# Attention scores turned round: table ids down the partitions, 512 tokens wide, and the maximum from a table

**Trace summary.** How to read it: one execution, slowest core, us unless ns; L and a number is a source line. 1 busy time by engine, 2 the same in 40 slices (tenths; PEclk the granted TensorE clock), 3 DMA queues, 4 the chain that set the end, 5 groups by cost and what they waited for, 6 DMA issues and landing times.

```text
span 575.1 us, 14307 instructions
## 1 busy us (share of the span) xinstructions
PE 514.5 (89%) x3878; PEld 417.5 (73%) x3878; DVE 451.3 (78%) x1543; ACT 337.7 (59%) x877; POOL 353.7 (62%) x540
## 2 busy tenths in 40 slices
PE   1984899989898989989898989899998989898985
PEld 0621888878787878878787878788787888786851
DVE  6965587898888886878789877878788878788653
ACT  2164487757575756657575746566576757475620
POOL 4232477767676766767576756667676747676731
PEclk9998599999999988989899979999899979899887
DMA  8914030313131312213131313122231313131010
GB/s 242 368 24 103 9 74 19 95 55 92 48 101 36 94 52 62 66 49 91 42 91 55 91 36 82 60 67 64 59 86 41 87 54 92 36 86 62 20 56 36
DMA packets 53785, 42.93 MB, mean 75 GB/s; under 512 B 11602, under 2 KB 44370, under 8 KB 53634
## 3 DMA queue, kind: packets, MB, share of 16 engines
q1 hardware_dynamic: 51010, 34.01, 21.1%
q0 software_dynamic: 2752, 8.65, 5.5%
HBM read 16.35 MB, written 8.73 MB: 44 GB/s over the span
## 4 chain that ended last, share of the span: by engine, by line
PE 66%; DVE 19%; issue 6%; SPq 3%; POOL 2%; DMA 1%; ACT 1%; DVEq 0%; POOLq 0%; ACTq 0%
PE tl L986 18%; PE av L960 11%; PE ring L941 8%; DVE mask_now L712 7%; PE av L964 6%; PE sc L926 6%; PE tl L969 6%; PE ring L896 5%; PE ring L942 3%; DVE sc L738 2%; DVE wv L820 2%; DVE wv L786 2%; SPq L307 2%; DVE st L792 1%; PE av L872 1%
## 5 line engine op out<-in xcount | busy, mean ns | idle before, releaser
L417 POOL TENSOR_TENSOR WC<-W,count_now 128x384 f32<-128x384 f32 x192 | 174.2, 907 | 125.0 <-ACT W L537 101.8
L738 DVE CUSTOM_DVE_ANT_0 sc<-sc,mask_now,down 128x168 f32<-128x168 f32 x512 | 176.3, 396 | 82.1 <-PE sc L926 81.5
L537 ACT ACTIVATE W<-sc,nb 128x168 f32<-128x168 f32 x512 | 172.9, 416 | 79.2 <-DVE nb L738 75.7
L986 PE MATMUL tl<-ids_row,oh_sum 128*128 128x512 f16 x640 | 192.7, 386 | 1.7 <-DVE oh_sum L812 1.4
L960 PEld LDWEIGHTS av<-v_a,WT 128*128 128x128 f32 x1024 | 157.4, 203 | 12.7 <-ACT WT L520 1.3
L960 PE MATMUL av<-v_a,WT 128*128 128x33 f32 x1024 | 150.8, 255 | 0.9 <-DMA v_rest<-v_b 0.9
L520 ACT COPY WT<-ring 128x512 f32<-128x512 f32 x192 | 109.4, 570 | 44.4 <-PE ring L942 43.3
L941 PE MATMUL ring<-ident,WC 128*128 128x128 f32 x512 | 94.1, 288 | 0.3 <-ACT WT L520 0.2
L986 PEld LDWEIGHTS tl<-ids_row,oh_sum 128*128 128x128 f16 x640 | 70.7, 120 | 21.5 <-issue 3.5
L926 PE MATMUL sc<-kstack,q 128*128 128x168 f16 x512 | 73.0, 248 | 7.9 <-DMA q<-qx 6.9
L419 POOL TENSOR_TENSOR WC<-W,count_now 128x120 f32<-128x120 f32 x192 | 80.0, 417 | 0.0
(11 more groups left out here) (109 smaller groups left out, 531.0 us busy)
## 6 DMA issues: line engine op xcount, KB each, us to landing
q<-qx SPq DMA_DIRECT2D x256, 64.0 KB, 2.1
out<-wv SPq DMA_DIRECT2D x32, 256.0 KB, 2.0
ids_row<-ids SPq DMA_DIRECT2D x1, 2048.0 KB, 9.9
wk<-wk_t SPq DMA_DIRECT2D x1, 1024.0 KB, 8.5
wq<-wq_t SPq DMA_DIRECT2D x1, 1024.0 KB, 12.4
wv<-wv_t SPq DMA_DIRECT2D x1, 1024.0 KB, 15.3
wp<-wp_t SPq DMA_DIRECT2D x1, 1024.0 KB, 12.5
wf<-wf_t SPq DMA_DIRECT2D x1, 1024.0 KB, 14.6
```

The lines of the kernel that those rows point to most:

```text
L417: nc.gpsimd.tensor_tensor(wide, w[:, :, 0:P], c[:, :, 0:P].to_broadcast([P, n, P]), ALU.mult).then_inc(s_weighted, 1)
L537: ex = nc.scalar.activation(W[:, j % NW, a, :], sc[j % 2][:, a * T:a * T + T], ACT.Exp, bias=nb[:, j % 4, a:a + 1], scale=-1.0)
L738: mx = nc.vector.tensor_tensor_reduce(scored, scored, m, down[:, 0:1], -NEG, ALU.add, ALU.min, nb[:, j % 4, a:a + 1])
L986: mm = nc.tensor.matmul(tl[s][:], a[:, s, c, :], b[:, c, :], start=(i == 0), stop=(i == len(passes) - 1))
```

**Timings so far.**

| | before |
|---|---|
| median of 3 runs | 578.72 us (573.04 to 581.82) |
| the profiled execution's time (its span) | 575.1 us |
| TensorE (PE) busy | 514.5 us, 89% |
| weight loads (PEld) busy, overlapping PE | 417.5 us, 73% |
| VectorE (DVE) busy | 451.3 us, 78% |
| ScalarE (ACT) busy | 337.7 us, 59% |
| GpSimd (POOL) busy | 353.7 us, 62% |
| chain that ended last, by engine | PE 66%, DVE 19%, issue 6%, SPq 3%, POOL 2% |

**Reference program.**

```python
h = softmax(catid_time_matrix, axis=1)[x]              # x: (4, 1024) ids, table 168 x 512
q, k, v = (layernorm(h) @ W.T for W in (Wq, Wk, Wv))   # 16 heads of 32
scores = einsum('bhqd,bhkd->bhqk', q, k) / sqrt(32)
attn = softmax(where(causal, -inf, scores))
h = h + (attn @ v) @ Wp.T
w_t = clip(round(weight / (mean(abs(weight)) + 1e-10)), -1, 1) * mean(abs(weight))
out = h + layernorm(h) @ w_t.T + bias
```

**Change tried.** Scores are now made with ids down the partitions and 512 tokens along the free axis, so that the exponentials come out as the attention's stationary operand has them. There are 8 blocks of 512 tokens and 22 score tiles in each: one of 128 ids for each of the 16 heads, and one for each group of heads that holds the remaining 40 ids of up to three heads in 120 partitions. A remaining-ids tile takes one 512-wide matmul per head, over operands padded with zeros. The shift of the softmax enters the score matmul as two more rows of the contraction (98 rows). It comes from a table: for each batch TensorE multiplies the queries by id with the keys by id in order of first appearance, VectorE scans each of the 16 heads for the running maximum (once over 128 and once over 40 partitions), the result (168 x 168 x 16) goes to DRAM, and GpSimd fetches 16 numbers for each token from it. These are split in two halves, turned by TensorE, stored to DRAM and loaded again into the two rows. The counts come from running sums along the tokens, and VectorE multiplies them into the exponentials, 512 wide. The table of the next batch is made while the current batch's blocks are worked on; that of the first batch stands ahead of the first scores. The loop is written out in 96 half-group stages and 18 more behind them; each of the 32 tiles passes through the two projections in stages three apart. Quantizing scales now come from norms of the weight matrices.

Only the core of the diff is shown:

```diff
+    BT = 512
+    NB = B * S // BT
+    BPB = S // BT
...
+    NW = 8
+    KS = 3 * HD + 2
...
+    G_AT = {0: 0, 1: 1, 2: 2, 3: 3, 7: 4, 8: 5, 9: 6, 11: 7}
+    K_AT = 5
+    M_FETCH, M_SPLIT, M_TURN = 8, 9, 10
+    PM_TASKS = 2 * NG
+    PM_AT = 7
+    LA = 2
+    O_FIRST = HALVES + LA
+    LAST = O_FIRST + 3 * (NT - 1) + 6
...
+    pm_dram = [nc.dram_tensor(f"masked_max{b}", [T * T, H], F32, kind="Internal").ap() for b in range(B)]
...
+    mt_dram = nc.dram_tensor("shift_rows", [2 * 2 * H, BT], F16, kind="Internal").ap()
...
-            def weight(q, jj):
-                n = len(heads[jj % NG])
-                pool.wait_ge(s_e, gkey(q, jj, 1))
-                if not known(q) or gkey(q, jj) >= NW:
-                    pool.wait_ge(s_ring_in, ring_of_group(q + (jj - NW) // SLOTS, (jj - NW) % SLOTS) + 1)
-                w, c = W[:, jj % NW, 0:n, :], count_now[:, jj // NG:jj // NG + 1, :]
-                wide = WC[:, jj % NW, 0:n * P].rearrange("p (a t) -> p a t", a=n)
-                rest = WC[:, jj % NW, n * P:n * T].rearrange("p (a t) -> p a t", a=n)
-                nc.gpsimd.tensor_tensor(wide, w[:, :, 0:P], c[:, :, 0:P].to_broadcast([P, n, P]),
-                                        ALU.mult).then_inc(s_weighted, 1)
-                nc.gpsimd.tensor_tensor(rest, w[:, :, P:T], c[:, :, P:T].to_broadcast([P, n, TB]),
-                                        ALU.mult).then_inc(s_weighted, 1)
...
-                        for a in range(n):
-                            ex = nc.scalar.activation(W[:, j % NW, a, :], sc[j % 2][:, a * T:a * T + T], ACT.Exp,
-                                                      bias=nb[:, j % 4, a:a + 1], scale=-1.0)
...
-                        m = mask_now[:, j // NG, :]
-                        for a in range(n):
-                            scored = sc[j % 2][:, a * T:a * T + T]
-                            mx = nc.vector.tensor_tensor_reduce(scored, scored, m, down[:, 0:1], -NEG, ALU.add, ALU.min,
-                                                                nb[:, j % 4, a:a + 1])
-                        mx.then_inc(s_nb, 1)
...
-            def copy_mask(q, s):
-                nc.vector.tensor_copy(mask_now[:, s % 2:s % 2 + 1, :],
-                                      mask[:, bass.ds(q * 2 + s, 1), :]).then_inc(s_mnow, 1)
...
-                for a, h in enumerate(heads[g]):
-                    mm = nc.tensor.matmul(sc[j % 2][:, a * T:a * T + T], q4[:, h, s * P:s * P + P], kstack[:, h, :],
-                                          start=True, stop=True, skip_group_check=True)
-                mm.then_inc(s_score, 1)
...
-            def transposes(p, j):
-                q, jj = group_behind(p, j, LT)
-                n = len(heads[jj % NG])
-                e = ring_index(p, "t", j)
-                pe.wait_ge(s_ring_out, e - 1)
-                if known(p) and gkey(q, jj) == 0:
-                    pe.wait_ge(s_va, 2)
-                pe.wait_ge(s_weighted, gkey(q, jj, 1) * 2)
-                bank, w = bank_at(p, "t", j), WC[:, jj % NW, :]
-                for a in range(n):
-                    nc.tensor.transpose(bank[:, a * P:a * P + P], w[:, a * P:a * P + P], ident[:])
...
+            def spread_shift(n):
+                buf = n % 2
+                sp.wait_ge(s_mt, n + 1)
+                wait(sp, s_score, (n - 1) * TILES)
+                sp.dma_start(mt_dram[2 * H * buf:2 * H * buf + 2 * H, :], m_t[:]).then_inc(s_mtd, 16)
+                sp.wait_ge(s_mtd, 16 * (n + 1))
+                sp.dma_start(q4[96:98, buf, :, :], mt_dram[2 * H * buf:2 * H * buf + 2 * H, :].rearrange("(l h) t -> l h t", l=2)).then_inc(s_q4m[buf], 16)
...
+            def store_pm(b, rest):
+                rows = pm_dram[b].rearrange("(i r) h -> i r h", i=T)
+                sp.wait_ge(s_pm, b * 2 * H + H * (1 + rest))
+                if rest:
+                    sp.dma_start(rows[P:T], pm_r[:]).then_inc(s_pmst, 16)
+                else:
+                    sp.dma_start(rows[0:P], pm_w[:]).then_inc(s_pmst, 16)
...
+            def fetch_shift(n):
+                b = n // BPB
+                pool.wait_ge(s_pmst, 32 * (b + 1))
+                pool.wait_ge(s_idx, b + 1)
+                wait(pool, s_m16, n - 1)
+                for s in range(TS):
+                    gp.indirect_dma_start(mg[:, n % 2, s, :], None, pm_dram[b][:, :],
+                                          bass.IndirectOffsetOnAxis(idx[:, n * TS + s:n * TS + s + 1].bitcast(U32), 0)).then_inc(s_mg[n % 2], 16)
...
+            def exponent(step):
+                k, n, g, i = step
+                act.wait_ge(s_score, k + 1)
+                wait(act, s_att, k - NW + 1)
+                rows = HG * TB if is_rest(g, i) else P
+                ac.activation(W[0:rows, k % NW, :], sc[k % 2][0:rows, :], ACT.Exp, scale=down[0:rows, 0:1]).then_inc(s_e, 1)
...
+            def order(b):
+                dve.wait_ge(s_pr_ps, b + 1)
+                for c in range(2):
+                    wait(dve, s_perm, 2 * b - 2 + c + 1)
+                    ve.tensor_scalar(junk[:, c, :], gd[:, 0:T], pc[:, c:c + 1], None, ALU.is_gt, ALU.add,
+                                     accum_out=rank[:, c:c + 1]).then_inc(s_rank, 1)
+                ve.scalar_tensor_tensor(out=idx_f[:], in0=ids_col[:, b * (S // P):(b + 1) * (S // P)], scalar=float(T),
+                                        in1=gd[:, T:T + S // P], op0=ALU.mult, op1=ALU.add).then_inc(s_idxf, 1)
+                for c in range(2):
+                    dve.wait_ge(s_rank, 2 * b + c + 1)
+                    dve.wait_ge(s_seen, b + 1)
+                    if b:
+                        dve.wait_ge(s_ord, (b - 1) * NG) if b > 1 else dve.wait_ge(s_bt, 2 * NG)
+                    ve.tensor_scalar(perm[:, c, :], id_free[:], rank[:, c:c + 1], seen[:, c:c + 1], ALU.is_equal, ALU.mult).then_inc(s_perm, 1)
+                dve.wait_ge(s_idxf, b + 1)
...
+            def scan_pm(b, i):
+                g, rest = i % NG, i // NG
+                n = TB if rest else P
+                dve.wait_ge(s_pm_ps, b * PM_TASKS + i + 1)
+                dest = pm_r if rest else pm_w
+                wait(dve, s_pmst, 32 * b)
+                for a, h in enumerate(heads[g]):
+                    last = ve.tensor_tensor_scan(dest[0:n, :, h], pm_bank(b, i)[0:n, a * T:a * T + T], lowest[0:n, :], LOWEST, ALU.max, ALU.max)
...
+            def split_shift(n):
+                dve.wait_ge(s_mg[n % 2], 64 * (n // 2 + 1))
+                dve.wait_ge(s_zero, 7)
+                wait(dve, s_mt_ps, n)
+                ve.tensor_scalar(m16[:, :, 0:H], mg[:, n % 2], 1.0 / SHIFT, None, ALU.mult).then_inc(s_mhi, 1)
+                dve.wait_ge(s_mhi, n + 1)
+                ve.scalar_tensor_tensor(out=m16[:, :, H:2 * H], in0=mg[:, n % 2], scalar=1.0 / SHIFT, in1=m16[:, :, 0:H],
...
+            def weight(step):
+                k, n, g, i = step
+                rest = is_rest(g, i)
+                rows = HG * TB if rest else P
+                dve.wait_ge(s_e, k + 1)
+                t0 = (n % BPB) * BT
+                w = W[0:rows, k % NW, :]
+                ve.scalar_tensor_tensor(out=w, in0=w, scalar=LARGE, in1=cnt[0:rows, (n // BPB) % 2, 1 if rest else 0, t0:t0 + BT],
+                                        op0=ALU.min, op1=ALU.mult).then_inc(s_w, 1)
...
+            def turned(bank, w, heads_now, by):
+                for a, h in enumerate(heads_now):
+                    for part in ((0, 3),) if w is kb else ((0, 2), (0, 1)):
+                        parts_now = w[:, :, h, part[0]:part[1], :].rearrange("p c r d -> p c (r d)")
+                        rows = slice(2 * HD, 3 * HD) if part == (0, 1) else slice(0, part[1] * HD)
+                        for c in range(2):
+                            mm = te.matmul(bank[rows, a * T:a * T + T], parts_now[:, c, :], by[:, c, :],
+                                           start=(c == 0), stop=(c == 1), skip_group_check=True)
+                return mm
...
+            def maxima(b, i):
+                g, rest = i % NG, i // NG
+                bank = pm_bank(b, i)
...
+                for a, h in enumerate(heads[g]):
+                    at = h * T + P * rest
+                    mm = te.matmul(bank[:, a * T:a * T + T], q_flat[:, at:at + P], k_ord[:, h, :], start=True, stop=True, skip_group_check=True)
+                mm.then_inc(s_pm_ps, 1)
...
+            def turn_shift(n):
+                ga_free(ga_use("m", n))
+                pe.wait_ge(s_m16, n + 1)
+                for s in range(TS):
+                    mm = te.matmul(ga[:, s * P:s * P + P], m16[:, s, :], ident16[:], start=True, stop=True, skip_group_check=True)
+                mm.then_inc(s_mt_ps, 1)
...
+            for kind, i in FIRST:
+                if kind == "b":
+                    build(i)
+                elif kind == "q":
+                    gather(0, i)
+                else:
+                    maxima(0, i)
+            pe.wait_ge(s_pm, 2 * H)
+            sums(1)
```

(166 more changed lines are left out.)

1245 lines of the change are left out of this document (597 added, 648 removed).

**Estimate beforehand.** TensorE was taken to set the pace, so its work per token counts. From 579 us, less 95 for its steady work, plus 25 for the first table and 15 for waits and a longer end: 524 us, range 490 to 565.

**After the run.** Change in run time: +13.0%.

The changed kernel takes 652.0 us (median of 4 runs, 648.5 to 656.7) against 578.7 us before: 1.130 times as long, with an interval of 1.121 to 1.140. The profiled execution spans 650.6 us.

A forecast was written before the change was run, and what follows sets the result against it.

The forecast's parts named there:

- the 95 us: TensorE's steady work: fall of about 95 us from removed transposes, less wider scores and the added matmuls for ordered keys and maxima.
- TensorE set the pace before: Steady state of the kernel before: TensorE busy 188.26 of 200 us and 224.33 of 240 us, VectorE 167.70 and 194.41.
- The table at the start: Ahead of the first attention, at 60.69 us before: the first batch's table, with a DRAM trip, adds about 25 us.
- The table inside the blocks: Ordered keys and maxima for three of the four batches: some 190 TensorE matmuls of 168 columns, 27 us.
- The transposes are worth 127 us: TensorE's 704 transposes removed: a full one costs 0.18 us (81.1 us / 448), about 127 us in all.
- Wider scores cost 5 us more: Score matmuls on TensorE: 256 of 512 columns at 0.30 us against 512 of 168 at 0.14, 77 against 72 us.
- VectorE's products take at most 0.74 us: VectorE takes 176 products, at most 0.74 us each by a 512-wide operation, plus 128 scans; it should stay below TensorE.
- 15 us for waits and a longer end: Allowance of 15 us for TensorE-VectorE waits inside a stage and an end longer than the 36 us before.
- The rival, slow scans: Scans of 0.8 us, 100 us on VectorE, set the pace; start grows 40 us; near 595 us; slower by over 2%: 0.09.

**Why the prediction was wrong.**

The forecast was 524 us: 579, less 95 for TensorE's steady work, plus 25 for a later start and 15 for waits and the end. Measured were 652.0 us. The step that failed is the 95 us: from the first to the last scores the kernel took 486.7 us against 492.7 before, only 6 us less. The main cause that the change lost time is the table of maxima: with the table's work left out the kernel took 574.2 us at a granted clock of 0.893, where the changed kernel took 652.4 us at 0.891. The table costs 78 us, more than the whole loss of 73; another execution without it took 554.8 us at a clock of 0.936. The forecast had 52 of these 78 us. The rest of the miss of 128 us lies in terms that were sized wrong or not seen. That TensorE set the pace before was right: with 512 of its transposes left out a pair of tiles took 26.6 us in place of 30.3.

- **The table at the start, forecast as 25 us: right for the table, too little for the start.** The first scores came at 92.4 us in the changed kernel and at 65.2 us without the table, so it costs 27 us there. But they came at 51.0 us in the kernel before: even without the table the start is 14 us longer, and the forecast had nothing for that.
- **The table inside the blocks, forecast as 27 us of matmuls: too little by 21 us.** A block of 512 tokens took 65 us while it prepared the next batch's table and 53 to 55 us while it did not; without the table the time from first to last scores fell from 486.7 to 438.3 us, by 48 us. Only matmuls were priced. TensorE's idle time in a block rises from 4 us to 8; some of that is seen as waits of the table's own, as every second group of ordered keys waits about 0.7 us for ScalarE's copy. The cost is not the table's alone: with GpSimd's additions cut to one column and the table left in, the second of each batch's two blocks fell from 65 to 56.5 us (its clock rose from 0.92 to 1.00), while the first stayed at 64.
- **"The transposes are worth 127 us": mis-sized, the largest error of the sum.** Busy time over count gave 0.18 us each. In the kernel before, with 192 of 704 transposes left, 512 were worth 67 to 77 us, some of it by a higher clock. Where both kernels had the clock at 1.00 they were worth 0.09 to 0.12 us each, and 704 at that price 64 to 82 us (an estimate). Start to start three transposes took 0.33 us. One lasts 0.285 us on average in the profile, but the next starts 0.11 us after it, so busy time over count prices what overlaps.
- **"Wider scores cost 5 us more": mis-sized.** From start to start a 512-wide score matmul took 0.22 us and a 168-wide one 0.07 us: 256 x 0.22 = 56 us against 512 x 0.07 = 36 us, so 20 us more by this estimate. Dividing overlapped busy time hid the ratio.
- **A cost not seen: the attention products now stand in a row.** Before, they alternated with 512-wide matmuls and cost 0.14 us; four in a row cost 0.20 us each. With the products put back between 512-wide matmuls (about two thirds of them) the kernel took 637.0 us, 15 us less. The page "TensorE: Matmul & The Clock Gate" of the Trainium skill says, under "Back-to-back issue gap", that in a stream of weight loads and matmuls both set the spacing; the trace fits, 0.20 us in a row against 0.14 us behind a 512-wide matmul.
- **"VectorE's products take at most 0.74 us": not beside GpSimd's additions, and the forecast had nothing for that.** The products are the 176 multiplications of the exponentials by the counts; the additions are two a tile, of the residual and the bias to the last projection. Alone the products took 0.68 us; beside the additions (1.27 us each) one took 3.69 us, and the centring went from 0.51 to 2.93 us. The bound came from an operation that reads PSUM, which did not stretch. With the additions one column wide the kernel took 608 us at a granted clock of 0.92, 44 us less, and at the same clock 26 to 31 us less. In the traces 12 us of the gain lie after the last scores and 24 us between the first centring and the last scores. The Trainium skill, page "SBUF — State Buffer", section "Who interferes with whom", says that a VectorE instruction with two SBUF inputs contends with a GpSimd instruction that reads SBUF, and that in a two-port mode, which tensor_scalar can enter, whoever issues first has the shared ports for the whole instruction while the other is blocked. The trace agrees: the two that stretched are the product with both inputs in SBUF and a tensor_scalar, while the subtraction that reads PSUM stayed between 0.68 and 0.69 us and the scans between 0.47 and 0.51.
- **"15 us for waits and a longer end": too little.** What follows the last scores grew from 31.4 to 71.5 us, by 40 us. The last block gives four tiles at once to the projections, and their stages then run one after another: 41.94 us of TensorE work in the last 73 us. Narrow additions took 12 us off and leaving out the table 3 us; the rest was not tried.
- **The rival, slow scans (0.8 us each) that make VectorE the limit and a start 40 us later, near 595 us, was right in its direction and in the start (41 us) and wrong in its reason.** A scan took 0.47 to 0.51 us, and VectorE was busy 65% of the time. Its 595 us follow from no sum that it gives.

Set against each other, 64 to 82 us saved on transposes and 48, 20 and 15 us paid for the table in the blocks, wider scores and products in a row leave nothing of the 95 us, and the stalls beside GpSimd come on top. That is an estimate: the prices come from separate runs and overlap, and the savings on VectorE are not in it.

With the table left out, the additions one column wide and the products between wide matmuls, the kernel took 529.0 us, 0.916 of before. Two of these three leave out work that the result needs. So the forecast's 524 us for the whole change are about what its body takes without the table and without the stalls beside the additions, and no run shows a way to keep both at that time.

**What to carry to other kernels.**

Price a matmul by the distance from start to start in the place where it stands, not by busy time over count: what surrounds it decides what it costs (here 0.14 us for an attention product behind a 512-wide matmul, 0.20 us in a row). When work is turned round, ask what the new form needs first (here a table for every batch) and price it with its hand-offs, inside the loop as well as ahead of it. Before an operation moves to another engine, look at which VectorE operations run beside GpSimd, and whether they read SBUF twice or stream from SBUF to SBUF.

**What the hardware showed that was not expected.**

The granted clock stays low while TensorE is busy. In the changed kernel it is 0.61 on average from 92 to 145 us (so a mix of 1.2 and 2.4 GHz), with TensorE busy 46.4 of 53 us; in that stretch scores and attention run without projections. With 108 filler matmuls before it the clock was 1.00 up to 100 us, and then 0.53 from 100 to 140 us with TensorE busy 33.9 of 40 us. In the changed kernel the first projection matmuls start at 167.3 us, and from 170 to 180 us the clock is 0.96. Without the table it is plainer still: from 90 to 130 us TensorE is busy all the time, at a clock of 0.50. In the changed kernel the first block took 58.9 us, more than the 55.4 us of a later block that has projections beside it and prepares no table. Why the clock is low there, and what it would be worth to have it back, stays open.

A VectorE operation can be held through two GpSimd instructions in a row: 2.93 us for 0.51 us of work, beside 1.27 + 1.27 us. In the kernel before the copy of the mask stretched too, from 0.20 us at its shortest to 3.12 us at its longest; what held it was not tested.
